# Computing the inverse roots of three LayerNorms on GpSimd instead of VectorE, in a decoder layer

**Profile.** How to read it: one execution, slowest core, us unless ns; L and a number is a source line. 1 busy time by engine, 2 the same in 40 slices (tenths; PEclk the granted TensorE clock), 3 DMA queues, 4 the chain that set the end, 5 groups by cost and what they waited for, 6 DMA issues and landing times.

```text
span 818.0 us, 24169 instructions
## 1 busy us (share of the span) xinstructions
PE 740.6 (91%) x9498; PEld 509.3 (62%) x9498; DVE 509.2 (62%) x1511; ACT 432.6 (53%) x889; POOL 292.0 (36%) x346
## 2 busy tenths in 40 slices
PE   8999999999999998799999879967688896888975
PEld 4666677567766765476686547655466785764543
DVE  6877663693576686246748753583478545733786
ACT  7888773557664453366535445520155763654241
POOL 6421211123312033534111463205225354437862
PEclk9999999999999998899999998997799998999997
DMA  9357556585475366655902631475135323413351
GB/s 309 115 144 212 150 158 168 145 240 157 120 207 154 99 182 175 208 137 153 281 34 60 171 115 41 165 217 189 40 97 151 112 81 121 128 70 149 135 178 79
DMA packets 123389, 119.58 MB, mean 146 GB/s; under 512 B 55440, under 2 KB 110864, under 8 KB 122768
## 3 DMA queue, kind: packets, MB, share of 16 engines
q1 hardware_dynamic: 116624, 101.52, 42.8%
q0 software_dynamic: 5376, 15.47, 5.0%
q10 hardware_dynamic: 1280, 1.05, 0.5%
HBM read 42.65 MB, written 66.97 MB: 134 GB/s over the span
## 4 chain that ended last, share of the span: by engine, by line
PE 71%; DVE 13%; issue 5%; another core or an unknown queue 5%; ACT 3%; DMA 1%; SPq 0%; POOL 0%; ACTq 0%; DVEq 0%
PE ps L1805 30%; PE ps L1813 17%; PE ps L1923 8%; PE ps L1904 3%; PE ps L1939 3%; PE ps L2047 3%; DVE xmax L1649 2%; PE ps L1940 1%; PE ps L2032 1%; DVE st L1433 1%; PE ps L2139 1%; DVE attn_mem L1615 1%; DMA xq<-wk 1%; PE ps L1967 1%
## 5 line engine op out<-in xcount | busy, mean ns | idle before, releaser
L1049 POOL TENSOR_TENSOR qk<-square,qk 128x512 f16<-128x512 f32 x64 | 74.7, 1168 | 144.0 <-ACT qk L1152 143.9
L1813 PE MATMUL ps<-attn_mem 128*64 128x65 f32 x1920 | 94.9, 226 | 5.0 <-issue 3.4
L1813 PEld LDWEIGHTS ps<-attn_mem 128*64 128x64 f32 x1920 | 79.7, 139 | 24.9 <-issue 23.4
L1805 PE MATMUL ps<-x_split,w_qkv 128*128 128x512 f16 x384 | 93.6, 381 | 0.3 <-DVE qk L1611 0.3
L1053 POOL TENSOR_TENSOR yT<-y,yT 128x512 f16<-128x512 f32 x20 | 23.2, 1159 | 197.9 <-ACT yT L1170 197.9
L1077 POOL DMA_INDIRECT rows_out<-attn_mem,dest x64 | 61.7, 964 | 84.2 <-ACT attn_mem L1261 65.2
L1198 ACT ACTIVATE prob<-ps 128x512 f32<-128x512 f32 x96 | 53.3, 605 | 33.6 <-PE ps L2047 15.0
L1155 ACT ACTIVATE attn_mem<-ps 128x512 f32<-128x512 f32 x64 | 34.9, 595 | 60.6 <-PE ps L1904 60.5
L1805 PEld LDWEIGHTS ps<-x_split,w_qkv 128*128 128x128 f16 x384 | 36.9, 98 | 42.2 <-issue 4.5
L1813 PEld LDWEIGHTS ps<-xv,prob 128*64 128x64 f32 x1536 | 49.9, 140 | 16.0 <-issue 12.2
L1070 POOL DMA_INDIRECT rows_in<-rows,slot_i x48 | 46.6, 971 | 36.8 <-DVE slot_i L1544 23.6
(11 more groups left out here) (317 smaller groups left out, 1897.2 us busy)
## 6 DMA issues: line engine op xcount, KB each, us to landing
rows_in<-zero_row SPq DMA_DIRECT2D x32, 576.0 KB, 4.5
rows_in<-zero_row SPq DMA_DIRECT2D x16, 720.0 KB
attn_mem<-rows_in SPq DMA_DIRECT2D x64, 144.0 KB
late_mem<-ffn_w SPq DMA_DIRECT2D x17, 384.0 KB, 3.6
y_parts<-yT SPq DMA_DIRECT2D x40, 128.0 KB
up_split<-late_mem SPq DMA_DIRECT2D x16, 256.0 KB, 3.8
rows_in<-zero_row SPq DMA_DIRECT2D x16, 144.0 KB
down_split<-late_mem SPq DMA_DIRECT2D x16, 128.0 KB, 3.8
```

Source lines behind the costliest of these rows:

```text
L1049: pool.tensor_tensor(parts[:, 3, :], square[:, n % 2, :], parts[:, 2, :], ALU.subtract).then_inc(p_sql.sem, 1)
L1805: ins = pe.matmul(dst, lhs(i), rhs(j), start=first and n == 0, stop=last and n == 2)
L1813: ins = pe.matmul(dst[at:at + COLS, :], lhs[:, at:at + COLS], rhs, start=start, stop=stop)
```

**Old kernel.**

- median of 3 executions: 821.45 us (820.18 to 823.97)
- the profiled execution: 819.76 us, span 818.0 us
- TensorE busy: 740.6 us, 91%
- VectorE busy: 509.2 us, 62%
- ScalarE busy: 432.6 us, 53%
- GpSimd busy: 292.0 us, 36%

**Computes.**

```python
def _layernorm(x, axis=-1, eps=1e-05):
    m = jnp.mean(x, axis=axis, keepdims=True)
    v = jnp.var(x, axis=axis, keepdims=True)
    return (x - m) / jnp.sqrt(v + eps)
...
    x = _layernorm(x + _L0_attn_ref(x, L0_attn_Wq, L0_attn_Wk, L0_attn_Wv, L0_attn_Wo, L0_attn_W_feat), axis=-1)
    x = _layernorm(x + _L0_xattn_ref(ctx_1024, x, L0_xattn_Wq, L0_xattn_Wk, L0_xattn_Wv, L0_xattn_lambda_q1, L0_xattn_lambda_q2, L0_xattn_lambda_k1, L0_xattn_lambda_k2), axis=-1)
    x = _layernorm(x + _L0_ffn_ref(x, L0_ffn_gate_w, L0_ffn_e_bias, L0_ffn_gate_proj, L0_ffn_up_proj, L0_ffn_down_proj, L0_ffn_shared_gate_w, L0_ffn_shared_up_w, L0_ffn_shared_down_w), axis=-1)
    return x
```

**Modification.** For blocks 0 to 2 VectorE writes the mean and variance of the sums in a tile of their own, `sum_mv`, with two slots. GpSimd takes them from there and computes the inverse root and the bias for ScalarE in 14 small steps, each on 128x4 elements and each waiting for the one before: GpSimd is given no scalar-tensor-tensor operation here, so that the ten steps of VectorE (nine of the root, one of the bias) become fourteen. ScalarE reads the results from `sum_rstd` and `shift`. In the last block's norm VectorE's wait for ScalarE's normalizations moves behind the root. No job moves in any engine's list.

```diff
@@ -50,7 +50,7 @@
 EXPERTS = NE + 1
 GU = 2 * D
 FW = GU + D
-ROOT_STEPS = 12
+ROOT_STEPS = 13
 
 
 
@@ -434,6 +434,12 @@
         pack_r = sb("pack_r", [P, max(TILES) // PER_R])
         pick = sb("pick", [WROW + NE, NE], F16)
         shift = sb("shift", [P, NT])
+
+        sum_mv = sb("sum_mv", [P, 2, NT, 2])
+        sum_v = sb("sum_v", [P, NT])
+        sum_a = sb("sum_a", [P, NT])
+        sum_b = sb("sum_b", [P, NT])
+        sum_rstd = sb("sum_rstd", [P, NT, 1])
         start_i = sb("start_i", [P, NGRP, NE], I32)
         start = sb("start", [P, NGRP, NE])
         zero_row = sb("zero_row", [P, D + NE + NOWHERES])
@@ -720,6 +726,7 @@
         pieces.append((gate_wT.rearrange("(k p) n -> p k n", p=P), w_gate[:, 0, :, :], w_gate[:, 1, :, :],
                        full_stage[:, 1024:1024 + KD * NE]))
         LATE_PIECES = len(pieces) - QKV_PIECES - 1
+        aggregated = fs_low.after(EXPERTS, NT); root_step = fs_high.after(EXPERTS, ROOT_STEPS)
         w_loaded = [signal(f"loaded{n}", 1, 16) for n in range(len(pieces))]
         y_stored = xs_first[0].after(16, 2 * PAIRS); yt_loaded = w_loaded[XG + YG].after(16, PAIRS)
         yt_sent = w_loaded[XG + YG + 1].after(16, PAIRS); yt_sent.unit = 1
@@ -1084,6 +1091,33 @@
                     pool.tensor_tensor(four[:, 0:2, :], four[:, 0:2, :], four[:, 2:4, :], ALU.add).then_inc(paired.sem, 1)
                     pool.wait_ge(*paired(i, 1))
                     pool.tensor_tensor(four[:, 0, :], four[:, 0, :], four[:, 1, :], ALU.add).then_inc(paired.sem, 1)
+                elif kind == "norm3" and b < NBLK - 1:
+                    steps = itertools.count(1)
+
+                    def step(ins):
+                        ins.then_inc(root_step.sem, 1)
+                        pool.wait_ge(*root_step(b, next(steps)))
+
+                    v, a, q, r = sum_v[:, :], sum_a[:, :], sum_b[:, :], sum_rstd[:, :, 0]
+                    pool.wait_ge(*aggregated(b, NT))
+                    if b:
+                        pool.wait_ge(*normed[2](b - 1, NT))
+                    step(pool.tensor_scalar(v, sum_mv[:, b % 2, :, 1], LN_EPS, None, ALU.add))
+
+                    step(pool.tensor_scalar(r.bitcast(I32), v.bitcast(I32), -0.5, float(0x5F3759DF), ALU.mult, ALU.add))
+
+                    step(pool.tensor_tensor(a, r, r, ALU.mult))
+                    step(pool.tensor_tensor(a, a, v, ALU.mult))
+                    step(pool.tensor_scalar(a, a, -0.5 * 0.375, 1.5 * 0.375, ALU.mult, ALU.add))
+                    step(pool.tensor_tensor(r, r, a, ALU.mult))
+                    step(pool.tensor_tensor(a, r, r, ALU.mult))
+                    step(pool.tensor_tensor(a, a, v, ALU.mult))
+                    step(pool.tensor_scalar(q, a, (64 / 9) ** 2, -10 / 3 * 64 / 9, ALU.mult, ALU.add))
+                    step(pool.tensor_tensor(q, q, a, ALU.mult))
+                    step(pool.tensor_scalar(q, q, 1.0, 5.0, ALU.mult, ALU.add))
+                    step(pool.tensor_tensor(r, r, q, ALU.mult))
+                    step(pool.tensor_tensor(a, sum_mv[:, b % 2, :, 0], r, ALU.mult))
+                    pool.tensor_scalar(shift[:, :], a, -1.0, None, ALU.mult).then_inc(centred.sem, 1)
                 elif kind == "dense keep":
                     pool.wait_ge(*dn_high(0, n + 1))
                     pool.tensor_tensor(dense_hT[:, n % DR, 1, :], dense_h[:, n % DR, :], dense_hT[:, n % DR, 0, :],
@@ -1277,7 +1311,7 @@
                 elif kind == "norm3" and b < NBLK - 1:
                     act.wait_ge(*centred(0, b + 1))
                     for c in range(NT):
-                        act.activation(sums[b % 2][:, c, :], sums[b % 2][:, c, :], ACT.Identity, scale=rstd[:, c, :],
+                        act.activation(sums[b % 2][:, c, :], sums[b % 2][:, c, :], ACT.Identity, scale=sum_rstd[:, c, :],
                                        bias=shift[:, c:c + 1]).then_inc(normed[2].sem, 1)
 
         @block.vector
@@ -1761,20 +1795,15 @@
                     four = yg[i % YG]
                     dve.tensor_tensor(total[:, n, :], four[:, 0, :], total[:, n, :], ALU.add).then_inc(folded.sem, 1)
                     dve.wait_ge(*folded(0, i + 1))
-                    statistics(n, total[:, n, :])
-                elif kind == "norm3" and b < NBLK - 1:
-                    if b:
-
-                        dve.wait_ge(*normed[2](b - 1, NT))
-                    marked()
-                    inverse_root()
-                    dve.scalar_tensor_tensor(shift[:, :], mv[:, :, 0], -1.0, rstd[:, :, 0], ALU.mult, ALU.mult
-                                             ).then_inc(centred.sem, 1)
-                elif kind == "norm3":
-                    dve.wait_ge(*normed[2](b - 1, NT))
+                    link(dve.bn_stats(st[:, n, :], total[:, n, :]))
+                    if b >= 2 and n == 0:
+                        dve.wait_ge(*centred(0, b - 1))
+                    dve.bn_aggr(sum_mv[:, b % 2, n, :], st[:, n, :]).then_inc(aggregated.sem, 1)
+                elif kind == "norm3" and b == NBLK - 1:
                     dve.wait_ge(*sum_stored(b - 1, 1))
                     marked()
                     inverse_root(W_SCALE)
+                    dve.wait_ge(*normed[2](b - 1, NT))
                     for c in range(NT):
                         dve.tensor_scalar(acc[:, c, :], totals(c), mv[:, c, 0:1], rstd[:, c, :], ALU.subtract,
                                           ALU.mult).then_inc(normed[2].sem, 1)
```

**Predicted.** TensorE was taken to bound the stage, stalling where ScalarE waits for VectorE's roots. Terms of +2.7 us (third root) and -1.7 (second) summed to +1.0 us: 822.4 us predicted, between 818.0 and 827.0.

**Outcome.** About level: a run takes 0.47% more time than it did.

The changed kernel took 824.75 us (median of 42, 819.36 to 830.8) against 821.62 us for the kernel before (42 runs): a ratio of 1.0047, 95% interval 1.0032 to 1.0061. By the ratio that is 3.9 us slower (2.6 to 5.0).

The account below looks back on a forecast made before the run.

Parts of the forecast that it names:

- The third root: GpSimd's chain ahead of the last expert's subtraction: that subtraction and the last down projection come about 4 us later; net +2.7 us.
- the two places: Second root, where TensorE resumes about 1.7 us earlier, and third root, where it is paid back with +2.7 us.
- within 0.5%: Whole kernel: the changed time stays within 0.5% of the time before; chance 0.70.
- The length of a chain: Small steps on GpSimd: an estimated 0.28 us each with the hand-over, 4 us for a chain.
- The rival by which a step costs 0.49 us: GpSimd's chains take 7 us, the second no earlier, the last pays 6: 828 us; slower by over 0.5% had 0.17.
- The second root: Chain queued on GpSimd behind four combines and four subtractions, ending at 792.5, not 794.3: TensorE resumes about 1.7 us earlier.
- The short stall of 0.84 us behind the first root: First chain runs at once on GpSimd (771.4 to 775.5) and removes a TensorE stall of 0.84 us.
- a shorter spell at the lower clock: TensorE behind the second stall: a shorter stall could also spare the low clock, worth 3 us.
- 0.5 us in hand: Slack TensorE had before the last down projection, against a last subtraction about 4 us later.
- 0.8 us won back at VectorE: VectorE's final statistics get back 0.8 us without the third root ahead of them.
- The sum: Whole change: +2.7 us at the third root less 1.7 at the second, +1.0 us.

**Why the prediction was right.**

**The main cause.** The third root's chain stands, on GpSimd, ahead of the last expert's subtraction, which doesn't need it (that subtraction is GpSimd's half of the last dense job, and TensorE's last down projection needs it). That puts 3.9 us of small steps on the path to the end and stops TensorE for 4.23 us before its last down projection, which then runs at the lower clock. With this one job moved behind the subtraction, the kernel took 817.56 us against 819.22 before (ratio 0.9994, 0.9961 to 1.0027); with this one root moved to GpSimd and the other two left on VectorE, the kernel lost at least as much as the whole change did (1.0064, 1.0035 to 1.0092, against 1.0047, 1.0032 to 1.0061).

**How far the forecast was right.** It had 822.4 us, about 1 us more than before; the change cost 3.9 us by the ratio. The direction, the two places and the mechanism were right. The size was a quarter of the measured one, and the ratio of 1.0047 lies at the edge of its likeliest case, "within 0.5%": the interval reaches beyond it.

**The length of a chain: right.** An estimate from the durations of larger operations (466 ns for 128 elements a partition, 1266 for 512) gave 0.28 us a step and 4 us for 14 steps. Measured: a step every 0.28 us, 3.9 to 4.0 us a chain. The rival by which a step costs 0.49 us is out. The Trainium skill, page "GPSIMD Engine Reference", section 3.1, gives some 156 ns of dispatch for an instruction of VectorE, and for GpSimd no figure, but two software hops of dispatch instead of one. This trace agrees: on four elements a step lasts 0.16 us on VectorE and 0.20 on GpSimd.

**The second root: right.** On GpSimd it was to queue behind four combines and four subtractions and so let TensorE go on 1.7 us earlier, still after a stall. TensorE went on 1.65 us earlier (24.09 instead of 25.74 us, both counted from the start of the last statistics of block 0), after 3.39 us instead of 4.15. The short stall of 0.84 us behind the first root was gone. Of the matmuls behind the stall fewer ran at the lower clock: the 63 up to the last down projection took 9.9 us instead of 11.2, another 1.2 to 1.3 us. The prediction had named a shorter spell at the lower clock as a possibility and left it out of its sum; that the shorter stall brought it is not shown, for with the third root alone moved the stall lasted 4.37 us and the same 63 took 9.8 us. Just ahead of its last down projection TensorE was 2.9 us ahead of the kernel before.

**The third root: right in kind, too small.** The prediction had the last subtraction about 4 us later and, with 0.5 us in hand, the last projection some 3.5 us later; less 0.8 us won back at VectorE that makes +2.7. Its own numbers give less: last statistics there at 805.57 and a chain of 4 us end at 809.6, which is 3.3 us behind the 806.29 of the subtraction before. Measured against those statistics, the subtraction came 3.2 us later. The statistics themselves came 1.4 us earlier than before, so that the last projection began 1.3 us later than before, where the prediction's terms make 3.5 - 1.7 = 1.8. What it had at nothing is the clock: behind the stall of 4.23 us the last 12 matmuls took 1.3 us more than before. And VectorE's final statistics gave back 0.4 us, not 0.8. So 1.3 + 1.3 - 0.4 = +2.2 us.

The same total, told from TensorE's side: it was 2.9 us ahead when it reached the last projection, and then lost 4.23 us in the stall and 1.3 us behind it, less the 0.4 us: +5.1. The statistics came only 1.4 us earlier, while TensorE came 2.9 us earlier: part of the lead was waited away.

**The sum.** -2.9 + 5.1 = +2.2 us in the stage, as measured there (46.8 to 49.0 us); the prediction had +1.0 by -1.7 + 2.7. Both terms were too small, and their errors partly cancel, which is luck and not a reading of the trace. The timed runs give +3.9 us (2.6 to 5.0), so that 1.7 us (0.4 to 2.8) are not explained by this pair of profiles. The new tiles alone cost at most 0.19% (1.6 us). In the three other kernels with a chain on GpSimd the ratio is worse than the stage of their one profile in the same way: with the third chain behind the subtraction -0.5 us against -3.1 in the stage, with the third root on VectorE -2.2 against -3.4, with the third root alone on GpSimd +5.2 against +3.1. With the tiles alone it is not so (-0.6 against +0.1). No run separates these. Whether the rest is the clock in this stage, which differs from execution to execution, or something ahead of it, stays open.

**Where VectorE's relief went.** Its first two chains took 5.7 and 6.2 us before, for ten operations that take 0.16 us each when GpSimd is idle. The third, put back on VectorE alone, took 2.2 us in a stretch where GpSimd was idle but for the first 0.4 us. The relief reached TensorE only through ScalarE's queue, and there GpSimd's turn in its own queue replaced VectorE's wait: 1.65 us, not the 6.2 taken off. In the changed kernel the chain of waits runs on GpSimd without a pause from the first root's first step (776.23) to the end of the second root (797.41): two chains of 4 us, four combines and four subtractions.

**What to carry to other kernels.**

An off-loaded chain is to be judged by what stands behind it in the receiving engine's queue: ask for each of its places which job there is on the way to the last matmul, and put the chain behind that job where nothing needs it sooner. The same move can be free or a gain at two places and a loss at a third, so that its parts are worth timing apart: here the first two roots on GpSimd and the third on VectorE gave 0.9973 (0.9941 to 1.0005, so that a gain is likely and not shown), the whole 1.0047. And an engine that is done sooner gains nothing where the next step waits for another: with the third chain behind the subtraction VectorE still waited 1.14 us at the end for ScalarE's normalization, which waited for that chain.

**What the runs showed of the hardware.**

- VectorE's small operations are stretched while a GpSimd tensor-tensor runs. Timelines of GpSimd and VectorE in the kernel before:

```profile
788.21 1.16 POOL L1089 TENSOR_TENSOR prob<-prob 128x512 f16<-128x512 f32 x1
...
791.90 1.15 POOL L1089 TENSOR_TENSOR prob<-prob 128x512 f16<-128x512 f32 x1
...
788.31 1.08 DVE L1441 TENSOR_SCALAR rstd<-root_v 128x4 int32<-128x4 int32 x1
...
791.99 1.08 DVE L1449 SCALAR_TENSOR_TENSOR rstd<-root_a,rstd 128x4 f32<-128x4 f32 x1
```

  The last of GpSimd's and the last of VectorE's end at 793.05 and 793.07: an operation that else takes 0.16 us lasted until GpSimd's had ended. The Trainium skill, page "SBUF — State Buffer", section "Who interferes with whom", says that a VectorE instruction with two SBUF inputs and a GpSimd instruction that reads SBUF contend for a pair of ports that is an exclusive lock; this trace agrees. The operation at 788.31 has one SBUF input and was held as long (until 789.39, GpSimd's until 789.37), so that two inputs are not the condition here.

- After stalls of almost the same length the clock was not the same. Matmuls behind the second stall, with the third chain behind the subtraction (stall of 3.44 us) and with the third root on VectorE (3.44 us), columns: stretch, length, busy time and count of PE, PEld, DVE, ACT, POOL, granted clock, DMA share, GB/s:

```profile
795.90:799.00 3.10, 3.10 (x16) 1.54 (x17) 2.98 (x5) 1.06 (x2) 3.02 (x4) 1.00 0.43 174
...
792.90:796.00 3.10, 3.06 (x16) 1.50 (x17) 2.94 (x5) 1.10 (x2) 3.02 (x4) 1.00 0.44 174
```

  The changed kernel had 0.60 there (over 4.3 us) after a stall of 3.39 us. The first 13 matmuls behind the stall took 4.5 us in the changed kernel and 2.8 in the run with the third chain behind the subtraction. That is 1.7 us for TensorE. Up to this place the two kernels do the same jobs in the same order, so that single profiles of such a stage can differ by that much without the change being the cause. Nor did the length alone decide: after 4.15 us the kernel before had 0.50 over 4.3 us, and with the third root alone moved to GpSimd it was 0.60 over 4.0 us after 4.37 us.
